# First norm of the attention taken from the mixer's transposed rows, scatters assigned to slots, router in half-sequence groups

## What was changed

- The attention's first norm is no longer computed for itself. The mixer's second norm and the attention's first norm normalize the same rows (the branch with layer 0's experts is skipped), so the mixer's transposed rows in PSUM are evicted twice: into h_all with one modulation and into h_next (new, 8 x 512 columns) with the other. In the branch, which is not run, h_next is made again.
- The queries, keys and values read h_next. The attention loses its statistics, root, scaling, transposes and eviction.
- The router works on half sequences (two chunks) throughout: 16 groups in place of 11.
- The scatters are assigned to slots by a table: four in each second slot, from slot 6 to slot 36. In a slot GpSimd issues its scatters first, and the power for the second norm is asked for in the slot that ends a group, not in the one behind it.
- In the mixer's slots 34 and 35 the attention's part of the slot is put inside the mixer's, ahead of its output rows.
- ScalarE computes one exponential in slot -9, ahead of the first of the attention.

```diff
@@ -374,6 +382,8 @@
                             act.wait_ge(S["c_mod"], 3)
                         ins = ac.activation(h_all[:, tb, at:at + P], bank[6][:, 3 * P:4 * P], ACT.Identity,
                                             scale=mod[:, 0, 4, tb:tb + 1], bias=mod[:, 0, 3, tb:tb + 1])
+                        ins = ac.activation(k.h_next[:, tb, at:at + P], bank[6][:, 3 * P:4 * P], ACT.Identity,
+                                            scale=mod[:, 1, 1, tb:tb + 1], bias=mod[:, 1, 0, tb:tb + 1])
                     ins.then_inc(S["s_aev"], 1)
                 if front and c == 0:
                     z_leaves(f, 2)
...
@@ -559,6 +569,8 @@
                     wait(dve, "s_y1", 3 * (b - 1) if b >= 1 else 0)
                     wait(dve, "s_sd", 2 * (b - 1) if b >= 1 else 0)
                     v.tensor_copy(ctot[:, b % 2].rearrange("p i w -> p (i w)"), bank[7][:, 384:416]).then_inc(S["o_r"], 1)
+                if between:
+                    between()
                 if ("out", s) in seventh:
                     t = s - 2
                     wait(dve, "o_w", seventh["out", s] + 1)
...
@@ -766,6 +780,7 @@
 
         k.ends = {"f_mm": len(ring), "f_ev": len(ring), "s_aev": len(turned), "o_w": len(seventh), "o_r": len(seventh), "conv": ring["conv", NB - 1, 3] + 1}
         k.mixer_slots = range(BEGIN, END)
+        k.next_ready = [turned[NC * b + NC - 1 + 4] + 1 for b in range(NB)]
         k.retired = [(n, NT) for n in ("l1_st", "l1_ag")] + [(n, NB) for n in (
             "l1_ve", "l1_rs", "l1_nm", "l1_xn", "h_lo", "res_1", "res_2", "s_wog", "d_raw", "d_neg", "d_exp", "d_ln", "d_dt", "d_dax", "d_da",
             "d_hi", "d_t", "d_bd")] + [("c_cu", 1), ("c_mm", 1), ("c_row_mm", 1), ("c_gate", 5), ("c_rk", 1), ("w_mul", NTAP), ("w_hi", NTAP + 1)]
...
@@ -1042,9 +1058,14 @@
         nn = in_front_of(P, 2, NC, D); ng = in_front_of(P, 2, NC, D)
         block = ctx.enter_context(nc.Block())
 
-        groups = [(s, 0, NC) for s in range(5)] + [(s, c, 2) for s in range(5, NB) for c in (0, 2)]
+        groups = [(s, 0, NC) for s in range(0)] + [(s, c, 2) for s in range(0, NB) for c in (0, 2)]
         ends_at = {s * NC + c + n - 1: g for g, (s, c, n) in enumerate(groups)}
         end_of = {g: m for m, g in ends_at.items()}
+        scatters_at, at = {}, 0.0
+        for q, (s, c0, n) in enumerate(groups):
+            for j in range(n):
+                at = max(at + (1.0 if n == NC else 0.75), end_of[q] + 5)
+                scatters_at.setdefault(int(at), []).append((q, j))
         groups_upto = lambda s: sum(1 for t, _, _ in groups if t <= s)
         BEGIN, END = -9, NT + 6
         chunk = lambda n: 0 <= n < NT
@@ -1055,9 +1076,14 @@
         def merged(mixer_body, body):
 
             for s in k.mixer_slots:
-                mixer_body(s, s // NC, s % NC)
-                for m in beside.get(s, ()):
-                    body(m, m // NC, m % NC, True)
+                def attention():
+                    for m in beside.get(s, ()):
+                        body(m, m // NC, m % NC, True)
+                if s < NT + 2:
+                    mixer_body(s, s // NC, s % NC)
+                    attention()
+                else:
+                    mixer_body(s, s // NC, s % NC, attention)
             for m in range(0, END):
                 body(m, m // NC, m % NC, True)
 
...
@@ -1208,29 +1232,26 @@
                 if m == 0:
                     mixer_left(pool)
                     g.memset(row[:, :, :, D + 2:ROW], 0.0)
-                if m - 1 in ends_at:
-                    q = ends_at[m - 1]
+                for q, j in scatters_at.get(m, ()):
+                    if chunk(m):
+                        wait(pool, "x_new", m)
+                    scatter(q, j)
+                if m in ends_at:
+                    q = ends_at[m]
                     n = groups[q][2]
                     wait(pool, "b_ve", q + 1)
                     wait(pool, "b_xn", q)
                     g.tensor_tensor(rs_b[:, 0:n], ve_b[:, 0:n], k.half_neg[:, 0:n], ALU.pow).then_inc(S["b_rs"], 1)
-                if c == 3 and seq(b + 3):
-                    s = b + 3
-                    wait(pool, "a_ve", s + 1)
-                    wait(pool, "a_nm", s)
-                    wait(pool, "a_xn", s)
-                    g.tensor_tensor(rs_a[:], ve_a[:], k.half_neg[:], ALU.pow).then_inc(S["a_rs"], 1)
-                for j in range(NC):
-                    if m - 5 - j in ends_at and j < groups[ends_at[m - 5 - j]][2]:
-                        if chunk(m):
-                            wait(pool, "x_new", m)
-                        scatter(ends_at[m - 5 - j], j)
 
             merged(mixer_of["gpsimd"](pool), body)
             with pool.If(kept["if"](pool)):
                 wait(pool, "q_queued", 16 * 2 * NT)
                 wait(pool, "e_tab", 1)
                 kept["gpsimd"](pool)
+                for s in range(NB):
+                    wait(pool, "n_ve", s + 1)
+                    wait(pool, "n_xn", s)
+                    g.tensor_tensor(rs_a[:], ve_a[:], k.half_neg[:], ALU.pow).then_inc(S["n_rs"], 1)
                 before = again(body)
                 wait(pool, "q_queued", 16 * 2 * NT)
                 wait(pool, "e_tab", 1)
@@ -1270,6 +1291,7 @@
                     ac.activation(bvT[:], bank[0][:, P:2 * P], ACT.Copy).then_inc(S["sc_exp"], 1)
                     wait(act, "f_mm", k.ends["conv"])
                     wait(act, "res_x", NB)
+                    ac.activation(eexp[:, 0:1], ones[:, 0:1], ACT.Exp)
                 n = m + 1
                 if chunk(n):
                     wait(act, "p_t", n + 1)
@@ -1283,20 +1305,6 @@
                     if n == 0 and first:
                         wait(act, "s_ymm", NT - NC)
                     ac.activation(pr[:, n % 3, :], bank[3 + n % 2][:], ACT.Exp, bias=nmx[:, n % 2:n % 2 + 1], accum_out=sm[:, n % 4:n % 4 + 1]).then_inc(S["sc_exp"], 1)
-                if c == 0 and seq(b + 2):
-                    s = b + 2
-                    wait(act, "a_nm", s + 1)
-                    if s >= 1:
-                        filled(act, ("h3", s - 1))
-                    for i in range(NC):
-                        ins = ac.activation(xn_a[:, i, :], x[:, s * NC + i, :], ACT.Identity, scale=rs_a[:, i:i + 1], bias=nm_a[:, i:i + 1])
-                    ins.then_inc(S["a_xn"], 1)
-                if c == 1 and seq(b + 2):
-                    s = b + 2
-                    filled(act, ("h3", s))
-                    if s >= 2:
-                        filled(act, ("v", s - 2))
-                    ac.activation(h3[:, s % 2, :], bank_of(("h3", s))[:], ACT.Identity, scale=mod[:, 1, 1, s:s + 1], bias=mod[:, 1, 0, s:s + 1]).then_inc(S["u_act"], 1)
                 if c == 2 and seq(b + 2):
                     s = b + 2
                     filled(act, ("q", s))
...
@@ -1447,12 +1458,6 @@
                     wait(dve, "x_new", n + 1)
                     wait(dve, "b_mv", n - 1)
                     v.bn_stats(st_b[:, n % 2, :], x[:, n, :]).then_inc(S["b_stats"], 1)
-                if c == 0 and seq(b + 2):
-                    s = b + 2
-                    wait(dve, "a_rs", s + 1)
-                    wait(dve, "a_xn", s)
-                    v.scalar_tensor_tensor(out=nm_a[:], in0=mv_a[:].rearrange("p c t -> p (c t)")[:, 0::2], scalar=-1.0, in1=rs_a[:],
-                                           op0=ALU.mult, op1=ALU.mult).then_inc(S["a_nm"], 1)
                 if c == 0 and seq(b + 1):
                     s = b + 1
                     filled(dve, ("v", s))
@@ -1472,18 +1477,6 @@
                     s, c0, n = groups[q]
                     wait(dve, "b_mv", m + 1)
                     v.tensor_scalar(ve_b[:, 0:n], mv_b[:, s % 2, c0:c0 + n].rearrange("p c t -> p (c t)")[:, 1::2], EPS, None, ALU.add).then_inc(S["b_ve"], 1)
-                if c == 3 and seq(b + 3):
-                    s = b + 3
-                    wait(dve, "a_mv", NC * s)
-                    for i in range(NC):
-                        v.bn_stats(st_a[:, i, :], x[:, s * NC + i, :]).then_inc(S["a_stats"], 1)
-                    wait(dve, "a_stats", NC * (s + 1))
-                    wait(dve, "a_nm", s)
-                    for i in range(NC):
-                        v.bn_aggr(mv_a[:, i, :], st_a[:, i, :]).then_inc(S["a_mv"], 1)
-                    wait(dve, "a_mv", NC * (s + 1))
-                    wait(dve, "a_rs", s)
-                    v.tensor_scalar(ve_a[:], mv_a[:].rearrange("p c t -> p (c t)")[:, 1::2], EPS, None, ALU.add).then_inc(S["a_ve"], 1)
                 if m - 1 in ends_at:
                     q = ends_at[m - 1]
                     s, c0, n = groups[q]
...
@@ -1635,27 +1643,21 @@
         def _(pe):
             t_ = nc.tensor
 
-            def turned(s):
-                bank_free(pe, ("h3", s))
-                wait(pe, "a_xn", s + 1)
-                for i in range(NC):
-                    mm = t_.transpose(bank_of(("h3", s))[:, i * P:i * P + P], xn_a[:, i, :], ident[:])
```

(64 more changed lines are left out.)

## What the kernel has to compute

```python
# layer 0
h = _layernorm(x) * (1 + ca) + sa
x = x + ga * _L0_attn_ref(h, ...)        # a Mamba-2 mixer
h = _layernorm(x) * (1 + cb) + sb
x = x + gb * _L0_ffn_ref(h, ...)         # 8 experts, top 2, an expert over its capacity is left out
# layer 1
h = _layernorm(x) * (1 + ca) + sa        # "first norm of the attention"
x = x + ga * _L1_attn_ref(h, ...)        # softmax attention
h = _layernorm(x) * (1 + cb) + sb
x = x + gb * _L1_ffn_ref(h, ...)         # router, 8 experts, top 2, a last norm
```

## Baseline

| what | value |
|---|---|
| median of 3 runs | 672.78 us (672.74 to 675.95) |
| profiled execution: time, span | 672.76 us, 671.0 us |
| busy: PE, DVE, ACT, POOL | 84%, 65%, 53%, 41% of the span |
| granted TensorE clock, mean | 0.929 |
| longest shares of the chain of waits | PE 41%, issue 38%, DVE 8%, POOL 4% |

### One profiled run, no edit

One profiled execution on the slowest core, in us unless ns is written; L12 is line 12 of the kernel. 1 busy time (PEld: TensorE's weight loads), 2 busy tenths in 40 slices (PEclk: granted clock), 3 DMA queues, 4 the chain that ended last, 5 costly groups with the idle time before them and its releaser, 6 DMA issues.

```text
span 671.0 us, 13896 instructions
## 1 busy us (share of the span) xinstructions
PE 564.4 (84%) x3533; PEld 468.5 (70%) x3533; DVE 435.8 (65%) x1646; ACT 357.0 (53%) x975; POOL 274.1 (41%) x326
## 2 busy tenths in 40 slices
PE   5688989898989999885899787966299999999593
PEld 3567777777777777674577665745199999999541
DVE  3535767676767566686678667756556666666357
ACT  4647474747484837244576554532056565656324
POOL 3212323232323232322014544666546666666433
PEclk9789999999999999889899789996589999999988
DMA  9499999991000000000440100111122222222283
GB/s 280 138 220 160 154 158 161 169 169 59 1 17 2 16 1 18 1 17 16 158 135 24 33 21 26 38 44 39 57 58 66 73 70 66 72 63 74 78 219 109
DMA packets 76003, 55.05 MB, mean 82 GB/s; under 512 B 10520, under 2 KB 68888, under 8 KB 75664
## 3 DMA queue, kind: packets, MB, share of 16 engines
q1 hardware_dynamic: 70352, 43.39, 35.0%
q0 software_dynamic: 4320, 8.99, 4.0%
q10 hardware_dynamic: 1248, 1.71, 0.7%
HBM read 40.88 MB, written 31.58 MB: 108 GB/s over the span
## 4 chain that ended last, share of the span: by engine, by line
PE 41%; issue 38%; DVE 8%; POOL 4%; DMA 3%; ACT 2%; SPq 2%; DVEq 0%; ACTq 0%; POOLq 0%
PE bank L1792 10%; PE bank L1810 9%; PE bank L634 3%; PE bank L636 2%; PE bank L736 2%; PE bank L635 2%; PE bank L733 2%; SPq L1151 2%; PE bank L1783 1%; PE bank L728 1%; PE bank L687 1%; DVE st_f L1601 1%; DVE arena L505 1%; PE bank L759 1%; POOL arena L275 1%
## 5 line engine op out<-in xcount | busy, mean ns | idle before, releaser
L1243 POOL DMA_INDIRECT results<-arena x71 | 76.0, 1071 | 56.3 <-ACT arena L1352 51.4
L280 POOL TENSOR_TENSOR arena<-arena,half_neg 128x1 f32<-128x1 f32 x32 | 17.6, 550 | 192.7 <-ACT arena L407 192.7
L1792 PE MATMUL bank<-front,arena 128*128 128x128 f32 x568 | 78.1, 282 | 2.0 <-issue 0.8
L1810 PE MATMUL bank<-h_all,front 128*128 x568 | 76.6, 278 | 0.1
L1792 PEld LDWEIGHTS bank<-front,arena 128*128 128x128 f32 x568 | 70.6, 195 | 5.1 <-issue 4.1
L1200 POOL DMA_INDIRECT queue<-arena,pos x64 | 63.3, 988 | 21.5 <-issue 16.6
L634 PE MATMUL bank<-h_hi,wc_hi 128*128 128x512 f32 x128 | 59.8, 467 | 13.5 <-ACT arena L401 12.3
L1810 PEld LDWEIGHTS bank<-h_all,front 128*128 128x128 f32 x568 | 69.6, 193 | 0.4 <-issue 0.3
L1574 DVE COPY arena<-arena 128x516 f32 x71 | 36.0, 507 | 43.1 <-PE bank L1792 33.5
L401 ACT ACTIVATE arena<-bank,arena 128x512 f32<-128x512 f32 x32 | 22.0, 687 | 59.6 <-PE bank L636 59.5
L635 PE MATMUL bank<-h_hi,wc_lo 128*128 128x512 f32 x128 | 52.7, 412 | 0.0
(11 more groups left out here) (272 smaller groups left out, 1479.1 us busy)
## 6 DMA issues: line engine op xcount, KB each, us to landing
queue<-in_pad_rows SPq DMA_DIRECT2D x8, 2178.0 KB, 36.3
arena<-queue SPq DMA_DIRECT2D x71, 66.0 KB
rows<-mod_rows SPq DMA_DIRECT2D x8, 384.0 KB, 6.4
x_keep<-x SPq DMA_DIRECT2D x8, 256.0 KB, 2.0
arena<-in_w SPq DMA_DIRECT2D x1, 2048.0 KB, 9.0
h_all<-in_w SPq DMA_DIRECT2D x1, 2048.0 KB, 8.2
h_all<-results SPq DMA_DIRECT2D x8, 256.0 KB, 4.8
arena<-results SPq DMA_DIRECT2D x8, 256.0 KB, 5.2
```

The lines of the kernel that those rows point to most:

```text
L1243: pool.indirect_dma_start(k.results, bass.IndirectOffsetOnAxis(ap=xg[:, c, D:D + 1].bitcast(I32), axis=0), yw[:, c, :], None).then_inc(S[f ...
L1792: mm = t_.matmul(bank[(2 if g < NG // 2 else 6) + p][:, g * P:g * P + P], wc[:, p, g * P:g * P + P], xt[:, p, :], start=True, stop=True)
L1810: mm = t_.matmul(bank[4 + p][:, 0:D], ht[:, p, g * P:g * P + P], w2[:, e, g, :], start=(g == 0), stop=(g == NG - 1))
```

## On the chip

The edit saved 3.8% of the run time.

The changed kernel takes 648.8 us (median of 10 runs, 646.87 to 652.03) against 675.18 us of the kernel before, run between them (10 runs, 672.74 to 677.75): a ratio of 0.9616, 95% interval 0.9589 to 0.9642, or 26 us faster. The two profiled executions have spans of 671.0 and 652.1 us, so their traces show 19 of these 26 us: the profiled execution of the kernel after took 653.93 us, more than any of its 10 runs, and that of before 672.76 us, near the least of its own.

The account below looks back on a forecast made before the run. No engine was held to be full; chunks passing one after another through TensorE, VectorE, ScalarE and GpSimd set the pace. Terms -4 - 4 + 2 - 3 - 2 = -11 us gave 662 us, range 650 to 673.

Parts of the forecast that it names:

- splitting the router's groups costs 6 us: Router: five more groups of some thirteen small VectorE operations, about 12 us, of which half was estimated to end on the path.
- spreading the scatters brings the last four chunks back to 4.2 us, 3.4 us.: Last four attention chunks, at 5.05 us where scatters heap up: spreading them restores 4.2 us a chunk, gaining 3.4 us.
- 10 us from its work in the attention: Attention: removing its first norm's statistics, root, scaling, transposes and eviction gains about 10 us; net of the split router 4 us.
- The join's 4 us: Join of mixer and attention: the exponential's 1.28 us table load, scaling and root leave the chain of waits; 4 us gained.
- The mixer's 2 us: Mixer: 32 more ScalarE evictions of about 0.36 us, 11.5 us in sum, mostly in idle time; 2 us lost.
- The end's 2 us: Behind the last chunk, up to the experts' first tile: the expert table must still be made, so only about 2 us go.

## Review

### Why the prediction was right in its direction and wrong in its size

The prediction was 662 us with a range of 650 to 673, a gain of 11 us; measured were 648.8 us and 26 us. In what follows "halves" are the router's groups of two chunks, "whole groups" those of four, as the kernel before has for five of its eight sequences; the attention's length runs from the first to the last write of a chunk's x, and an interval from one such write to the next. Each length is of one profiled execution; the ten times of either kernel lie within 5.2 us.

**The main cause.** The kernel before issued eight scatters for each whole group (two for each of its chunks) beside the attention, in the trace six in a row behind one of GpSimd's powers for the router's norm and two more right ahead of the next, and these held up the chunks from the twelfth on, not only the last four. With all scatters moved behind the attention and nothing else changed, the attention took 110.7 us in place of 134.4, so the scatters beside it cost 23.7 us. The change brought it to 114.3 us with the scatters still beside it. With dummy operations of about equal length in the scatters' places it took 123.1 us: 12.4 us of the cost come from GpSimd's order, where the power that VectorE waits for stands behind the scatters and the attention's own power, and the other 11.3 us come only with the scatters themselves.

**How a wait of 2 us grows.** In the kernel before, VectorE idles 2.12 us for the power at 377.50, and TensorE 1.77 us behind it at 378.92. From 378 to 385 us the granted TensorE clock is at the lower of its two levels, 1.2 GHz, and again for 3.4 us at 399 and at 419 us, each time in such a wait of TensorE or right behind it, and for 13.6 us from 450, in a wait of 4.54 us; over the attention it averaged 0.90. After the change it is 0.99, and TensorE's busy time there falls from 112.7 to 103.7 us with nearly the same number of matmuls (677 and 675). With the scatters behind the attention it was 1.00, with the dummies 0.94, so a part of the 11.3 us is this clock too (TensorE busy 108.7 us with the dummies). That the waits bring the clock down is read from this order in time; no run holds the clock fixed.

**The step that failed: "splitting the router's groups costs 6 us".** The prediction counted the halves' added VectorE operations and left out what a group's size does to the scatters. On top of norm and slots the halves gained 9 us: without them the kernel took 663.16 us against 680.11 of the kernel before, a gain of 17 us, where the whole change would take 654.0 us. That is the 15 us which the prediction missed, for its sum without this term is -17 us as well. Halves alone made the kernel faster too, 666.5 us against 677.81. Their own price is small: without scatters beside them the attention is 112.8 us with halves and 110.7 us with whole groups. With halves at most four scatters stand in a row in the middle of the attention, where there were six.

**The second step that failed: "spreading the scatters brings the last four chunks back to 4.2 us, 3.4 us."** The 4.2 us were taken for the undisturbed pace. They were read in a stretch in which the scatters were already at work: with the scatters away, the same kernel ran 3.6 us an interval (110.7 us for 31). The term was mis-sized because the baseline held the very cost that it was meant to show: the last four intervals went from 20.2 to 14.1 us, a gain of 6 us, and the 27 before them gained 14 us. Nor was it the table of slots that brought this: with norm and halves in and the scatters in their old places the ratio to the kernel before is 0.9623, with the table 0.9616.

**The norm: direction right, size near.** The prediction had 10 us from its work in the attention and 4 us at the join. With the norm taken from the mixer and nothing else but the join changed, the attention took 125.5 us in place of 134.4 and the kernel 15 to 19 us less. With halves and slots already in, it shortened the attention from 119.6 to 114.3 us, and the time's ratio to the kernel before from 0.9731 to 0.9616, about 8 us. What the norm's own work costs with no scatters about was not measured: no kernel had both the norm taken away and the scatters behind the attention.

**The join's 4 us.** In the profiled execution after they are missing: the attention's first x is written at 330.0 us, before at 329.7. But that execution took 653.93 us, 5 us more than the median. Two more kernels with the same norm and join, but whole groups, wrote it at 326.2 and 325.9 us, and one with halves and the old places of the scatters at 333.4; from 284 us to that x the granted TensorE clock was 0.91, 0.91 and 0.67, and 0.84 in the execution after. So most of the 4 us was there in the executions with more of the higher clock (0.87 before); which case is the usual one stays open. The exponential's table load of 1.28 us moved to 285 us, into the mixer's last part.

**The mixer's 2 us.** They did not appear. The 27th chunk's x of the mixer is written at 283.9 us, before at 284.6: the 32 second evictions fit into ScalarE's idle time.

**The end's 2 us.** They did not come either. From the last x to the last scatter it is 16.5 us in both kernels. In both the last twelve scatters follow each other, and the table of tiles is made behind the last group in any case.

**The parts do not add up, they share one cost.** Ratios to the kernel before: halves alone 0.9858; halves and slots 0.9731; norm and slots 0.9754; norm and halves 0.9623; all three 0.9616. Slots are worth 1.3% while the attention's norm keeps GpSimd waiting in the middle of its queue, and nothing once that norm is gone. That the sum without the split came out at the measured 17 us is in part luck: the 5 us that it had from the slots and the end did not come in that kernel either, where from the last x to the last scatter it was 20.7 us, and 16.5 before.

**What stays open.** How the scatters themselves cost 11.3 us. The kernel before shows one of the places, in its timeline near the end of the attention (the bracket is the idle time before an instruction and what ended it):

```profile
444.21 1.05 PE L1683 MATMUL bank<-front 128*128 128x128 f32 x8
...
445.89 0.15 DVE L1435 RECIPROCAL rinv<-sm 128x1 f32<-128x1 f32 x1
...
449.32 0.96 POOL L1200 DMA_INDIRECT queue<-arena,pos  x1 [0.30 <-issue]
450.29 0.74 POOL L1216 TENSOR_TENSOR rs_b<-ve_b,half_neg 128x2 f32<-128x2 f32 x1
450.38 0.35 DVE L1445 SCALAR_TENSOR_TENSOR x<-bank,rinv,x 128x128 f32<-128x128 f32 x1 [4.19 <-remote]
```

VectorE needed the product of the matmuls that the trace has ending at 445.27, and its own reciprocal at 445.89. It began at 450.38, after 4.19 us of idling, right behind TensorE's semaphore update (the signal that the product is there) at 450.30 and the end of eight scatters in a row. The granted clock was at its higher level, 2.4 GHz, up to 449.8 us, so it is not the reason of this wait. With whole groups and no scatters beside the attention, with or without the dummies, these updates come 0.01 us after the recorded end, every time in the attention. VectorE has three waits of this kind in the attention before (0.41, 4.19 and 2.07 us, all behind 429 us; "remote" is an update that the trace ties to no recorded end) and none with the dummies; after the change the longest is 0.93 us. The Trainium skill (Perfetto Trace Analysis, "Summary: the profiler window per engine type") says that TensorE's recorded end is an estimate and that the propagation of a semaphore lies outside the window; the trace agrees in so far as here the recorded end and the update are 5.0 us apart. How a gap of this size comes about no run here shows. Whether the matmuls themselves ran late, or only their update, was not settled.

### What to carry to other kernels

An engine that is neither busy nor on the path can set the pace by its order: look at what stands ahead of the small operation that another engine waits for, above all when a group of work lets loose several DMA issues at once. Before a pace from a profile is used as the undisturbed one, ask whether the cost that is to be removed is already in it; moving the suspect work out of the stage altogether shows the floor in one run. A larger group saves instructions (2.1 us here, from one execution each), but the DMA issues that it lets loose at once can cost ten times that. And compare two profiled executions in a stretch only beside its granted clock: the same join took 42 to 49 us here.

### What the runs showed of the hardware

- Each scatter of 128 rows holds GpSimd for 0.96 us, and in a row each starts 1.27 us after the start of the one ahead. The Trainium skill (GPSIMD Engine Reference, "4. When to use GPSIMD") says that a pair of GpSimd's own cores writes the descriptors of such a DMA; the trace agrees in so far as GpSimd itself is busy for each scatter and runs nothing else in that time; which of its cores work it does not show.
- A power on 128 x 4 elements takes GpSimd 1.0 us, about as long as a scatter.
- With scatters in a row the updates of TensorE's semaphores can come microseconds behind the recorded end of the matmul (5.0 us for the chunk at 445 us above); with arithmetic of about the same length in their places they came after 0.01 us.
